# Part of the attention score maxima formed over pairs of keys, with ScalarE taking the positive part of a difference

**Trace summary.** The page is one execution under the profiler, slowest core; times in us unless marked ns, Lnnn a source line. Parts: engine busy times, 40 slices in busy tenths (PEclk is TensorE's granted clock), DMA queues, the critical chain, the costliest instruction groups (busy, mean ns, idle before and its releaser), DMA issues.

```text
span 2381.5 us, 34012 instructions
## 1 busy us (share of the span) xinstructions
PE 1913.3 (80%) x11886; PEld 728.6 (31%) x11886; DVE 1837.3 (77%) x2868; ACT 1425.4 (60%) x2159; POOL 298.7 (13%) x371
## 2 busy tenths in 40 slices
PE   2666688888888888888888888887777778689884
PEld 2333112212122212222212222213665444346553
DVE  3873999999999999999999999951333888568677
ACT  1112187887877878787878878785221344467542
POOL 0002000000000001522222212000004655000000
PEclk9976599999999999999999999999999888889896
DMA  4033101111101111111111111003555443232221
GB/s 120 20 88 117 50 31 32 55 34 37 52 30 56 32 41 53 54 44 34 45 36 36 45 32 46 13 8 86 164 162 144 113 123 84 76 88 58 88 69 34
DMA packets 156247, 150.76 MB, mean 63 GB/s; under 512 B 34490, under 2 KB 131774, under 8 KB 156094
## 3 DMA queue, kind: packets, MB, share of 16 engines
q1 hardware_dynamic: 147742, 131.48, 18.7%
q0 software_dynamic: 8352, 17.29, 2.5%
HBM read 85.81 MB, written 62.13 MB: 62 GB/s over the span
## 4 chain that ended last, share of the span: by engine, by line
PE 61%; DVE 15%; ACT 13%; DMA 4%; issue 3%; SPq 1%; POOL 0%; ACTq 0%; DVEq 0%; POOLq 0%
PE PS L1592 21%; PE PS L1620 13%; ACT probs L1222 10%; PE PS L1574 6%; DVE mxp L790 5%; DMA stacks<-xe_d 2%; PE PS L1667 2%; PE PS L1722 2%; PE PS L1822 1%; PE PS L1840 1%; PE PS L1731 1%; ACT SG L1206 1%; DMA xs_d<-SG 1%; PE PS L1843 1%; PE PS L1825 1%
## 5 line engine op out<-in xcount | busy, mean ns | idle before, releaser
L790 DVE TENSOR_REDUCE mxp<-PS 128x1 f32<-128x1024 f32 x1024 | 1203.0, 1219 | 131.7 <-PE PS L1574 126.3
L1222 ACT ACTIVATE probs<-PS 128x512 f32<-128x512 f32 (+1 forms) x1408 | 1041.4, 790 | 261.9 <-PE PS L1620 259.4
L1620 PE MATMUL PS<-stacks 51*128 51x512 bf16 x2048 | 539.9, 385 | 139.3 <-ACT probs L1222 135.7
L1574 PE MATMUL PS<-stacks 48*128 48x512 bf16 x2048 | 513.8, 391 | 74.3 <-DVE mxp L790 51.2
L1592 PE MATMUL PS<-probs,VH 128*32 128x512 f32 x4096 | 547.2, 606 | 2.6 <-ACT probs L1222 0.7
L1620 PEld LDWEIGHTS PS<-stacks 51*128 51x128 bf16 x2048 | 136.0, 93 | 799.5 <-ACT probs L1222 762.1
L1491 POOL DMA_INDIRECT VP<-oe_d,ROWI x128 | 133.2, 1041 | 373.4 <-issue 343.7
L1473 POOL DMA_INDIRECT xe_d<-xn_s,rows_s x128 | 124.5, 973 | 382.1 <-PE PS L1592 354.9
L1574 PEld LDWEIGHTS PS<-stacks 48*128 48x128 bf16 x2048 | 121.5, 95 | 142.3 <-DVE mxp L790 96.0
L811 DVE TENSOR_TENSOR stacks<-stacks,PS 128x640 f32<-128x640 f32 x32 | 26.2, 819 | 168.9 <-ACT stacks L1254 168.9
L1592 PEld LDWEIGHTS PS<-probs,VH 128*32 128x32 f32 x4096 | 81.6, 108 | 191.5 <-issue 152.2
(11 more groups left out here) (346 smaller groups left out, 2020.1 us busy)
## 6 DMA issues: line engine op xcount, KB each, us to landing
xe_d<-zt SPq DMA_DIRECT2D x16, 640.0 KB
stacks<-xe_d SPq DMA_DIRECT2D x32, 320.0 KB, 3.4
oe_d<-stacks SPq DMA_DIRECT2D x32, 320.0 KB, 3.0
o_d<-SG SPq DMA_DIRECT2D x256, 32.0 KB, 1.6
ews<-in_ew_dram SPq DMA_DIRECT2D x33, 192.0 KB, 2.8
stacks<-ql_d SPq DMA_DIRECT2D x64, 96.0 KB
stacks<-kl_d SPq DMA_DIRECT2D x64, 96.0 KB
stacks<-ql_d SPq DMA_DIRECT2D x64, 64.0 KB
```

What stands on the lines that cost most here:

```text
L790: v.tensor_reduce(mxp[:, n // 2, n % 2:n % 2 + 1], MXB[n % 2].rearrange("p a c -> p (a c)"), X_AX, ALU.max).then_inc(mx_done, 1)
L1222: act.activation(probs[:, at:at + n * 512], EXB[e % 2][:, 0:n, :].rearrange("p a c -> p (a c)"), ACT.Exp, scale=float(1.0 / np.sqrt(np.flo ...
L1574: mm = pe.matmul(MXB[n % 2][:, i, :], QS[w][o:o + MAXROWS, (n // 2) * P:(n // 2 + 1) * P], KS[w][o:o + MAXROWS, key:key + 512], start=True ...
L1620: mm = pe.matmul(EXB[e % 2][:, i, :], KS[w][o:o + KROWS + 3, kt * P:(kt + 1) * P], QS[w][o:o + KROWS + 3, q0:q0 + 512], start=True, stop=True)
```

**Old kernel.**

| what | value |
|---|---|
| median of 3 runs | 2385.95 us (2380.42 to 2400.9) |
| profiled execution, its own time | 2383.33 us |
| its span | 2381.5 us |
| busy, TensorE products | 1913.3 us, 80% |
| busy, VectorE | 1837.3 us, 77% |
| busy, ScalarE | 1425.4 us, 60% |
| maxima on VectorE (L790), 1024 passes | 1203.0 us |
| exponentials on ScalarE (L1222), 1408 passes | 1041.4 us |

**Reference program.**

```python
scores = jnp.einsum('bshd,bthd->bhst', q, k) * (1.0 / np.sqrt(DK).astype(np.float32))
a = jax.nn.softmax(scores, axis=-1)
o = jnp.einsum('bhst,bthd->bshd', a, v).reshape(b, s, DH)
```

**Patch.** For two keys a and b, max(a, b) = b + max(a - b, 0). The projection stage also writes the difference of the first and the second 512 keys of each 1024, in three bf16 parts. In a paired chunk bank 0 receives the score of the key difference and bank 1 the score of the second key; ScalarE writes the positive part of bank 0 to SBUF; VectorE adds it to bank 1 and takes the maximum over 512 columns in one instruction. Paired are the first 42 chunks of all and after them every eighth (m % 8 == 2), four per unit. ScalarE's instruction stands right after the exponentials of the turn in which TensorE forms the chunk. Three transfers are added to each unit's load, three stores to each pair of projection blocks, and the stores and splits of k now follow those of the difference. A few clears move to GpSimd, and semaphores are renamed.

```diff
+def max_turns():
+    turns, chunk = {}, CHUNKS + AHEAD
+    for u in range(UNITS):
+        for e in range(EXPS):
+            if chunk < min(CHUNKS * UNITS, CHUNKS * (u + 1) + AHEAD + CHUNKS * (e + 1) // EXPS):
+                turns[u, e] = chunk
+                chunk += 1
+    return turns
+MAX_TURN = max_turns()
+PAIRED = [m for m in range(CHUNKS * UNITS) if m < CHUNKS + AHEAD or m % 8 == 2]
+PAIR_NO = {m: i for i, m in enumerate(PAIRED)}
...
+        ym_rows = YM.rearrange("p t c -> p (t c)")
+        KD = [ym_rows[:, i * 512:(i + 1) * 512].bitcast(BF16) for i in range(4)]
+        EXCESS = [ym_rows[:, 2048 + i * 512:2560 + i * 512] for i in range(2)]
+        KD_FULL = ym_rows[:, 3072:3584]
+        LARGER = [ym_rows[:, 3072 + i * 512:3584 + i * 512] for i in range(2)]
+        KD_PARTS = [QS[3][:, i * 512:(i + 1) * 512] for i in range(3)]
...
             def qkv_blocks(k, last=False):
                 for w in range(2):
...
+                    store_parts(2 * k + w, w, ql_d, QS, qs_ready, ql_st)
+                hold(ks_ready, 2 * k + 1)
+                for lv in range(3):
+                    sp.dma_start(kd_d[lv, :, bass.ds(k * 512, 512)], KD_PARTS[lv]).then_inc(kd_st, 16)
+                for w in range(2):
+                    store_parts(2 * k + w, w, kl_d, KS, ks_ready, kl_st)
...
+                for r in range(3):
+                    n = 3 - r
+                    d_src = kd_d[0:n, bass.ds(g * DK, DK), b * S // 2:(b + 1) * S // 2]
+                    row = (0, 3, 5)[r] * DK
+                    sp.dma_start(KD[w][row:row + n * DK, :], d_src).then_inc(qk_ld[w], 16)
...
+            def split_difference(k):
+                v.wait_ge(k_out, 2 * k + 2)
+                link(v.tensor_tensor(KD_FULL, f_(KF[0]), f_(KF[1]), ALU.subtract))
+                after(v, kd_st, 48 * k)
+                link(v.tensor_copy(KD_PARTS[0], KD_FULL))
+                link(v.tensor_tensor(KD_FULL, KD_FULL, KD_PARTS[0], ALU.subtract))
+                link(v.tensor_copy(KD_PARTS[1], KD_FULL))
+                link(v.tensor_tensor(KD_PARTS[2], KD_FULL, KD_PARTS[1], ALU.subtract))
+
             def split_qk(k):
                 for w in range(2):
+                    split(2 * k + w, w, QF, q_out, QS, qs_ready, ql_st)
+                split_difference(k)
+                for w in range(2):
+                    split(2 * k + w, w, KF, k_out, KS, ks_ready, kl_st)
...
                 for n in range(CHUNKS):
-                    v.wait_ge(mxs_ready, CHUNKS * uu + n + 1)
-                    v.tensor_reduce(mxp[:, n // 2, n % 2:n % 2 + 1], MXB[n % 2].rearrange("p a c -> p (a c)"), X_AX, ALU.max).then_inc(mx_done, 1)
+                    m, best = CHUNKS * uu + n, mxp[:, n // 2, n % 2:n % 2 + 1]
+                    v.wait_ge(mxs_ready, m + 1)
+                    if m in PAIR_NO:
+                        v.wait_ge(excess_ready, PAIR_NO[m] + 1)
+                        v.tensor_tensor_reduce(LARGER[PAIR_NO[m] % 2], MXB[n % 2][:, 1, :], EXCESS[PAIR_NO[m] % 2], 1.0, float(np.finfo(np.float32).min), ALU.add, ALU.max, best).then_inc(mx_done, 1)
+                    else:
+                        v.tensor_reduce(best, MXB[n % 2].rearrange("p a c -> p (a c)"), X_AX, ALU.max).then_inc(mx_done, 1)
...
+            def excess(m):
+                act.wait_ge(mxs_ready, m + 1)
+                act.activation(EXCESS[PAIR_NO[m] % 2], MXB[m % 2][:, 0, :], ACT.Relu).then_inc(excess_ready, 1)
...
+                    if MAX_TURN.get((u, e)) in PAIR_NO:
+                        excess(MAX_TURN[u, e])
...
+            for m in range(CHUNKS + 4):
+                excess(m)
             write_rows(0)
+            for m in range(CHUNKS + 4, CHUNKS + AHEAD):
+                excess(m)
...
-                    mm = pe.matmul(MXB[n % 2][:, i, :], QS[w][o:o + MAXROWS, (n // 2) * P:(n // 2 + 1) * P], KS[w][o:o + MAXROWS, key:key + 512],
-                                   start=True, stop=True)
+                    keys = KD[w][0:MAXROWS, 512 * (n % 2):512 * (n % 2) + 512] if i == 0 and CHUNKS * uu + n in PAIR_NO else KS[w][o:o + MAXROWS, key:key + 512]
+                    mm = pe.matmul(MXB[n % 2][:, i, :], QS[w][o:o + MAXROWS, (n // 2) * P:(n // 2 + 1) * P], keys, start=True, stop=True)
```

More of the change, by code:

```diff
@@ L157, in build @@
         kl_d = dram("kl_d", (3, P, N), BF16)
+        kd_d = dram("kd_d", (3, P, N // 2), BF16)
         zs_d = dram("zs_d", (N, DI))
@@ L306, in build @@
         hout = [HH[i][0:DH, 0:B * P].rearrange("p (b s) -> p b s", b=B) for i in range(2)]
-        dve_chain, act_chain = sem("dve_chain"), sem("act_chain")
+        dve_chain = sem("dve_chain")
         ch = Chain(nc.vector, dve_chain)
@@ L324, in build @@
             sem(n) for n in ("qk_ready", "v_ready", "q_out", "k_out", "v_out", "qs_ready", "ks_ready"))
-        ql_st, kl_st = sem("ql_st"), sem("kl_st")
+        ql_st, kl_st, kd_st = sem("ql_st"), sem("kl_st"), sem("kd_st")
+        excess_ready = sem("excess_ready")
         qk_ld = [sem(f"qk_ld{i}") for i in range(4)]
@@ L341, in build @@
         clip_chain = sem("clip_chain")
-        h_zero, h_level, h_carried = sem("h_zero"), sem("h_level"), sem("h_carried")
+        h_level, h_carried = sem("h_level"), sem("h_carried")
         GROUPS = UNITS // 4
@@ L449, in _ @@
             hold(xct_st, 16 * NB)
-            hold(h_zero, 1)
+            hold(ones_set, 1)
             xnb = xn_d.rearrange("(b s) d -> s b d", b=B)
@@ L472, in load_block, with store_parts @@
                 sp.dma_start(f_(XC[w]), xct_d[:, bass.ds(j * 512, 512)]).then_inc(xc_ld[w], 16)
+            def store_parts(j, w, parts, src, ready, stored):
+                hold(ready, j + 1)
+                hold(stored, 48 * j)
+                for lv in range(3):
+                    sp.dma_start(parts[lv, :, bass.ds(j * 512, 512)], part(src, lv, w)).then_inc(stored, 16)
             def qkv_blocks(k, last=False):
                 for w in range(2):
[L476 to L480, removed]
-                    if not last:
-                        load_block(j + 2, w)
+                    if not last:
+                        load_block(2 * k + w + 2, w)
+                    store_parts(2 * k + w, w, ql_d, QS, qs_ready, ql_st)
+                hold(ks_ready, 2 * k + 1)
+                for lv in range(3):
+                    sp.dma_start(kd_d[lv, :, bass.ds(k * 512, 512)], KD_PARTS[lv]).then_inc(kd_st, 16)
+                for w in range(2):
+                    store_parts(2 * k + w, w, kl_d, KS, ks_ready, kl_st)
             load_block(0, 0)
@@ L488, in _ @@
             hold(kl_st, 48 * NB)
+            hold(kd_st, 48 * NB // 2)
             def load_unit(u, g, b, w):
@@ L510, in _ @@
             for u in range(4):
-                hold(ones_set, 4 + 2 * u + 2)
+                hold(ones_set, 5 + 2 * u + 2)
                 load_unit(u, u // 2, u % 2, u)
@@ L519, in _ @@
             load_max(0, 0)
-            hold(ones_set, 13)
+            hold(ones_set, 14)
             sp.dma_start(oe_d[E * CAP:E * CAP + 1, :], zt[0:1, 0:D]).then_inc(zero_st, 16)
@@ L669, in _ @@
             link(v.memset(spl[:, :, :], 0.0))
-            v.memset(hst[0][:, :, :], 0.0).then_inc(h_zero, 1)
             v.wait_ge(c_ld, 16 * NCONST)
@@ L771, in _, with split @@
             v.tensor_copy(ROWI[:, :, :], row).then_inc(rows_done, 1)
+            def split(j, w, full, evacuated, parts, ready, stored):
+                f = f_(full[w])
+                v.wait_ge(evacuated, j + 1)
+                link(v.tensor_tensor(f, f, part(parts, 0, w), ALU.subtract))
+                after(v, stored, 48 * (j - 1))
+                link(v.tensor_copy(part(parts, 1, w), f))
+                v.tensor_tensor(part(parts, 2, w), f, part(parts, 1, w), ALU.subtract).then_inc(ready, 1)
+            def split_difference(k):
[6 more added lines that the diff above has]
+                link(v.tensor_tensor(KD_PARTS[2], KD_FULL, KD_PARTS[1], ALU.subtract))
             def split_qk(k):
                 for w in range(2):
[L776 to L783, removed]
+                    split(2 * k + w, w, QF, q_out, QS, qs_ready, ql_st)
+                split_difference(k)
+                for w in range(2):
+                    split(2 * k + w, w, KF, k_out, KS, ks_ready, kl_st)
             repeat(v, NB // 2, split_qk, ch)
@@ L969, in _ @@
             v.tensor_tensor(q0, q0, b_(r_), ALU.subtract).then_inc(exp_in, 1)
-            v.wait_ge(exp_out, 2)
+            v.wait_ge(exp_out, 3)
             link(v.tensor_scalar(d0, d0, 0.0, None, ALU.max))
@@ L1018, in _ @@
             spread_decays(0)
-            v.wait_ge(exp_out, 3)
+            v.wait_ge(exp_out, 4)
             link(v.tensor_reduce(r_, q1, X_AX, ALU.add))
@@ L1340, in _ @@
             act.activation(alog[:, 2, :], alog[:, 0, :], ACT.Exp)
-            act.activation(dtt[:, 1, :, :], dtt[:, 0, :, :], ACT.Exp).then_inc(act_chain, 1)
-            act.wait_ge(act_chain, 1)
```

(18 more changed lines are left out.)

**Forecast.** It took the chain of waits through TensorE's score and value products and ScalarE's exponentials as the bound. 2386 less 6 (steady units) less 1 (first chunks' saving, mostly given back) made about 2380 us, range 2346 to 2414 us.

**After the run.** Change in run time: +1.2%.

The changed kernel takes 2416.78 us (median, 2413.3 to 2422.38) against 2386.54 us: ratio 1.0117, 95% interval 1.0095 to 1.0138. It is slower, by 30 us, and 2416.78 lies above the stated range of 2346 to 2414 us.

A forecast was written before the change was run, and what follows sets the result against it.

The forecast's parts named there:

- its strongest way: Attention: ScalarE's passes gate the next scores, 60% of 31 x 4 x 0.597 us, no VectorE return: 2430 us; slower 0.27.
- the added work there: End of projections: five difference passes, about 3 us, and three more transfers before the first chunk, about 2 us.
- VectorE's relief: Steady attention: VectorE sheds about 0.54 us per paired chunk, 2.2 us per unit; expected return 0.6 us per unit.
- ScalarE's charge: Steady attention: four added ScalarE passes, 2.4 us per unit, mostly vanish in its idle time; 0.4 us per unit charged.
- The feared case: Attention: 60% of ScalarE's added passes land on the chain with no return from VectorE, 2430 us; slower 0.27.
- The paired chunk's late arrival: Steady attention: a paired chunk reaches VectorE one ScalarE pass later, eating some of its gain; no separate size.
- The first 42 chunks: Start of attention, all paired: 1.0 us per chunk instead of 1.13 us, 6 us saved.

The follow-up runs named there:

- pairing alone: Changed kernel with the projection stage of the kernel before, no differences formed or stored, difference buffers filled from the first 512 keys: 2402.44 us, ratio 1.0065.

**Why the prediction was wrong.**

It forecast next to no change, 2380 us against 2386; the kernel got 1.2% slower. A slower kernel was named as possible (chance 0.27), with ScalarE's passes on the chain as its strongest way. Two terms failed, and the first stands behind most of the loss.

1. **Main cause: the q and k projections ahead of attention take 100.3 us instead of 78.8.** The prediction charged the added work there about 5 us, as if it were paid once at the end: a last set of difference passes and three more transfers before the first chunk. What it left out is that the diff puts the differences, and the k splits and k stores behind them, into a loop whose next turn waits for that very store. The chain after shows the ring: difference passes on VectorE, k split, difference stores and k store in one queue, 1.95 us until the store lands, then ScalarE's next k evacuation (4.00 us of waiting), then TensorE's next product. The wait comes in three turns, 12.2 us in all, and 9.2 us more stand between the last k evacuation and the first chunk. (About 2 us of the loop's growth are longer busy time of TensorE, whose granted clock was lower there, 0.65 against 0.74.) With the differences made, but no score using them, the kernel took 2408.12 us against 2385.96, so 22 us of the 30 measured are here. With the same number of passes and stores moved behind everything that the loop waits for, it took 2393.77 us, against 2389.65 for the kernel before beside it: the work is nearly free, its place is not. Passes ahead of the last k split, in the old order of stores, still gave 2404.03 us against 2385.96, and there the next block's load came late.

2. **VectorE's relief returned nothing.** The step was: VectorE sheds 0.54 us per paired chunk, TensorE waits 27.1 us for it in 1200 us, so 0.6 us per unit come back. The shedding was right (692 against 1219 ns), the return was not. That wait was 27.1 us after the change as well, and 26.7 us with VectorE's full load and ScalarE's extra passes. A wait was taken for a bound that shrinks with the engine's work. It was the sum of 57 short ones, two per unit, which end on the passes of the 5th and the 29th chunk; the shortened passes are the 3rd, 11th, 19th and 27th, and VectorE stood idle for TensorE (0.30 and 0.65 us) just ahead of the two that count. The trace of before had shown this. With ScalarE's extra passes alone, VectorE relieved of nothing, the turns took 1368.2 us; with VectorE's short passes added and no link between the two engines, 1369.1. The short passes without ScalarE's were not run.

3. **ScalarE's charge was nearly right.** Predicted 0.4 us per unit, measured 0.56 (42.67 against 42.11 us, ScalarE's passes alone), 16 us over the kernel. (The prediction's own 42.7 us for a unit before the change was a misreading: it divides 1200 us by 900 passes, but the maxima end at about 1582 us, ahead of the window's end at 1600.) Four passes of 0.6 us are 2.4 us per unit, so a little under a quarter is paid; the exponentials held 17.4% of the chain before, and one case does not make a rule of that. Set against a return of nothing, this is the second loss: pairing alone took 2402.44 us against 2385.96. The feared case, that 60% of ScalarE's passes land on the chain, did not come.

4. **The paired chunk's late arrival, expected to eat some gain, had nothing to eat.** VectorE stood idle 1.28 us ahead of each paired chunk; with that link cut it was 0.11 us, and the turns took 1369.1 us against 1368.6 with it. Only the first chunks felt the link: 37.8 us without it, 44.9 with it.

5. **The first 42 chunks** saved 3.2 us of the 6 predicted (44.9 against 48.1 us): 1.07 us each, not 1.0.

The Trainium skill, "Perfetto Trace Analysis", section "Identifying the Most-Contended Engine", calls the engine with the highest occupancy the most contended and says to optimise it first (TensorE and the DMA engines it judges by other measures). Of the engines that it judges by occupancy VectorE led here, 182.86 of 200 us, and taking work from it gave nothing; the measurement decides, and the chain of waits, with VectorE at 4.9%, had pointed that way. The Trainium skill, "DMA: Bandwidth & Descriptors", section "Anatomy of one DMA — SWDGE (gpsimd) path", puts the fixed cost of a transfer on that path at about 2.0 us; the k stores here go through SyncE's queue, another path, so no run here tests that figure; the one in the ring landed after 1.95 us.

What stays open: the three runs with the projection instructions of before and the three added loads took 81.9 to 85.1 us there, against 78.8. The loads are 1.6 to 2.0 us of that (from GpSimd's first clear to the first chunk); the other 1.6 to 4.4 are in the loop, where TensorE's granted clock averaged 0.66 to 0.70 against 0.74. Why it was granted later there was not tried. Nor was the order of stores parted from the place of the difference passes, and the 1.7 us ahead of the projections and the 2.1 us behind the turns were not traced to a cause.

**What to carry to other kernels.**

Price added work by the place where it stands: in a loop, follow each buffer from its writer through the store to the writer that reuses it, since a pass put ahead of that store is paid in every turn. A wait on the engine to be relieved is not yet a gain: look which of its instructions the waits end on, whether those are the ones that get shorter, and whether the engine stood idle just ahead of them. Price the engine that takes the work over by the waits that its own work already causes, and not by its idle share: here ScalarE stood idle a fifth of the time, and still a little under a quarter of what it was given was paid. An edit that is to price work by itself has to take it off every ring; one that moves it from one ring to another tells little.

**What the runs showed of the hardware.**

The add-and-maximum of 128x512 f32 (one operand in PSUM, one in SBUF) runs as two instructions, 692 ns and an accumulator read of 83 ns; two in a row start 0.61 us apart (264.32 and 264.93). ScalarE's pass of 128x512 took 595 ns from PSUM and 624 ns from SBUF.
